# One block for context, attention, feed-forwards and retrieval, with no barrier between, and attention's late pieces directly behind their group of heads

## The edit

`prepare` becomes the class `Context`, whose pieces are a stream of their own, `p`, in the same block as the rest; the barrier is gone, and the pieces of `p` stand in each engine's list among those of attention and of the table. The context's own order changes: the queries of the core's rows now come third, before the second half of the keys, and the memory last. Attention of tile 0 waits for two pairs of context tiles, and for the queries and masks; that of tile 1 for all four pairs (`await_ready`). The first feed-forward waits for all of the context (`await_all`), since its buffers lie where the context's were; attention's buffers now have 25 KB per partition of their own. The reciprocal root of the RMS norm goes from ScalarE (Sqrt) and VectorE (reciprocal) to GpSimd (a power of -0.5). The context uses PSUM banks 5 to 7 once attention has banks 0 to 4. In `attention_parts` all late pieces that are due follow a unit, instead of one of them. Loads are issued in another order: the core's own rows third, the weights of the first feed-forward ahead of the last index arrays. Some semaphores are merged. The lists of the later streams differ in a few places. Functions of `Context` that do what those of `prepare` did are left out of this diff.

```diff
--- before.py
+++ after.py
-def give_back_semaphores(nc, free):
-
-    nc.clear_and_free_semaphores([n for n in sorted(free) if n not in nc.free_semaphores])
-    nc.all_engine_barrier()
-
-
-def prepare(nc, io, mem, g, ps):
...
+class Context:
...
+    OWN, MEM = 2, 5
+    GROUPS_OF_TILES = 6
+    TURN_BANK = (0, 1, 0, 5, 5, 7)
+    ROWS_BANK = (2, 3, 2, 6, 6)
+    V_BANK = (4, 5, 7, 5)
+    UNIT_BANK = (6, 7, 7, 5)
+    Q_BANK = (6, 7)
+    MEMORY_BANKS = (6, 7, 5, 6, 7, 5, 6, 7)
...
+    def await_ready(self, engine, t):
+
+        engine.wait_ge(self.kT_taken, self.PAIRS if t else 2)
+        engine.wait_ge(self.v_taken, self.PAIRS if t else 2)
+        if t == 0:
+            engine.wait_ge(self.qT_taken, GROUPS)
+            engine.wait_ge(self.masks_ready, 3)
+
+    def await_all(self, engine):
+
+        engine.wait_ge(self.kT_taken, self.PAIRS)
+        engine.wait_ge(self.v_taken, self.PAIRS)
+        engine.wait_ge(self.memory_by_act, 8)
+        engine.wait_ge(self.memory_by_dve, 4)
+        engine.wait_ge(self.lambda_step, 5)
...
+    def pool_root(self, pool, i):
+        pool.wait_ge(self.sumsq_ready, i + 1)
+        pool.tensor_scalar(self.mean_sq[:, i, :], self.sumsq[:, i, :], 1.0 / HALF, RMS_EPS, ALU.mult, ALU.add).then_inc(self.mean_sq_ready, 1)
+        pool.wait_ge(self.mean_sq_ready, i + 1)
+        pool.tensor_tensor(self.rroot[:, i, :], self.mean_sq[:, i, :], self.neg_half[:, :], ALU.pow).then_inc(self.rroot_ready, 1)
+
...
     def pe_scores(self, pe, t, grp, n):
         g, ps = self.g, self.ps
         self.await_slot(pe, ("attn_scores", t, grp, n))
+        if grp == 0 and n == 0:
+            g.context.await_ready(pe, t)
...
-        dve.bn_stats(self.stats[:, :], X).then_inc(self.stats_done, 1)
-        dve.wait_ge(self.stats_done, 1)
-        dve.bn_aggr(self.mean_var[:, :], self.stats[:, :]).then_inc(self.aggr_done, 1)
+        self.g.context.await_all(dve)
+        dve.bn_stats(self.stats[:, :], X).then_inc(self.moments_step, 1)
...
 INTERLEAVED = {
     "pe":
-        "a*20 x0 a x0 a x0*4 a*2 x0*2 a x0 a*2 x0 a*2 r0 a r0*2 a r0 a r0*2 x1*10 r1*6 r0*10 r1*10 r0*10 r1*10 r0*6 x0*2 r1*6 "
-        "x0 x1 x0 x1 x0*3 x1 x0 x1 x0 x1*5",
+        "p*12 a p*4 a*3 p*3 a*2 p*2 a*2 p a*2 p*2 a p*2 a p a p*2 a*5 x0 a*3 x0 a x0*3 a x0*3 a*2 x0 a*2 x0 a*2 r0 a r0*2 a r0 "
+        "a r0*2 x1*10 r1*6 r0*10 r1*9 r0 r1 r0*9 r1*10 r0*6 x0*2 r1*6 x0 x1 x0 x1 x0*3 x1 x0*2 x1*6",
     "act":
-        "a*2 l a*2 l*3 a*3 l*4 a*3 l*2 a l*2 x0 a*2 x0*2 l*4 x0*2 a*2 l*4 a x0 a r0 a l*2 r0*2 l r0 x1 r0*2 l x1*2 r0*4 x1*2 "
-        "r0*4 x1 r0*4 r1*2 r0*7 r1*4 r0*2 l*2 r1*2 r0 r1 r0 r1 l*2 r0*2 r1*4 r0*4 r1*4 r0*4 r1*5 r0 r1*2 r0*3 r1*2 r0*2 r1 r0 "
-        "r1*3 r0*4 r1*4 r0*2 r1*4 r0*2 r1*4 r0*2 r1*5 r0 r1*2 r0*3 r1*2 r0*2 r1*4 r0*2 r1*4 r0*4 r1*4 r0*5 r1 r0*2 r1*3 r0*2 "
-        "r1*9 x0*4 x1*4",
+        "p*15 a p a p*3 a p a l*4 p*2 a*3 p*2 l*2 a l*2 p*4 a*2 l*2 a l*2 x0 a*2 x0*2 l x0 l*3 x0 a*2 l*4 a x0 a r0 a r0*3 l*2 "
+        "r0 x1 r0 l*2 x1 r0*4 x1*3 r0*4 x1 r0*4 r1*2 r0*7 r1*4 r0 l r0 l r1*2 r0 r1*2 l*2 r0*3 r1*4 r0*4 r1*4 r0*4 r1*5 r0*2 "
+        "r1*2 r0*2 r1*2 r0*3 r1*4 r0*4 r1*4 r0*2 r1*4 r0*2 r1*4 r0*2 r1*5 r0*2 r1*2 r0*2 r1*2 r0*2 r1*4 r0*2 r1*4 r0*4 r1*4 "
+        "r0*5 r1 r0*2 r1*3 r0*2 r1*9 x0*4 x1*4",
     "dve":
-        "l*4 a l*4 a l*4 a x0*2 l*3 x0 l x0 a l x0 l x0 l*2 x0*3 l*3 a l r0*2 a x1 r0 x1 r0*7 l x1*2 r0*4 x1 r0 x1 r0 x1*2 r0*2 "
-        "x1 r0*4 l*2 r0*6 l r1 r0 r1*9 r0*2 r1 r0 r1*2 r0 r1*3 r0*4 r1 r0*2 r1*5 r0*6 r1*6 r0*6 r1 l r0*6 r1*2 r0 r1*8 l r1*6 "
-        "r0*2 r1*6 r0*2 r1*6 r0*6 r1 r0*6 r1*10 r0*6 r1*6 r0*6 r1*6 r0 r1*7 l x0*3 x1 x0 x1*2 x0*3 x1*4",
+        "p*17 l*2 p*5 l p l*2 p l p a l*4 a p*2 a l*2 x0 l*2 x0 l*3 x0 l a x0*2 l*3 x0 l x0*3 l*3 a l r0*2 a x1 r0*2 x1 r0*6 l "
+        "x1 r0*4 x1 r0*2 x1*2 r0 x1*2 r0*2 x1 r0*3 l*2 r0*6 l r1 r0 r1*9 r0*2 r1 r0 r1*2 r0 r1*3 r0*4 r1 r0*2 r1*5 r0*6 r1*6 "
+        "r0*6 r1 l r0*6 r1 r0 r1*9 l r1*6 r0*2 r1*6 r0*2 r1*6 r0*6 r1 l r0*6 r1*10 r0*6 r1*6 r0*6 r1*6 r0 r1*7 x0*4 x1*3 x0*2 "
+        "x1 x0 x1*3",
     "pool":
-        "l*11 x0 l*7 x0 l*5 x1 l r0*4 x1 r0*4 r1*4 l*3 r0*2 r1*2 r0*2 r1*2 l r0*4 r1*8 r0*4 r1*2 r0*2 r1*2 r0*2 r1*4 x0 x1",
+        "p*8 l*5 p l*3 p*2 l*8 x0 l*10 x0 l*6 x1 r0*4 x1 r0*4 l r1*4 l*2 r0*2 r1*2 r0*2 r1*2 l r0*4 r1*8 r0*4 r1*2 r0*2 r1*2 "
+        "r0*2 r1*4 x0 x1",
 }
+
+
+CONTEXT_ORDER = {
+    "pe":
+        "turn 0, rows 0, turn 1, values 0, rows 1, turn 2, turn_keys 0, rows 2, values 1, turn_keys 1, turn_queries 0, "
+        "turn_queries 1, turn 3, rows 3, values 3, turn 4, turn_keys 3, rows 4, values 4, turn 5, turn_keys 4, memory 0, "
+        "memory 1, memory 2, memory 3, memory 4, memory 5, memory 6, memory 7",
+    "act":
+        "turned 0, squares 0, turned 1, values 0, squares 1, turned 2, turn_keys 0, squares 2, values 1, turn_keys 1, "
+        "turn_queries 0, turn_queries 1, exps 0, turned 3, squares 3, values 3, turned 4, turn_keys 3, squares 4, values 4, "
+        "turned 5, turn_keys 4, memory 0, memory 1, memory 4, memory 5, memory 6, memory 7",
+    "dve":
+        "moments 0, normalise 0, moments 1, normalise 1, moments 2, sums 0, normalise 2, units 0, moments 3, sums 1, masks 0, units 1, "
+        "sums 2, units 2, normalise 3, moments 4, lambda_sums 0, normalise 4, lambda 0, sums 3, units 3, moments 5, "
+        "normalise 5, sums 4, units 4, memory 2, memory 3",
+    "pool":
+        "rstd 0, rstd 1, rstd 2, root 0, rstd 3, root 1, root 2, rstd 4, root 3, rstd 5, root 4",
+}
+
+
+def context_parts():
+    for engine, steps in CONTEXT_ORDER.items():
+        for step in steps.split(", "):
+            name, n = step.split()
+            yield engine, (f"ctx_{name}", int(n))
 
 
...
         yield "act", ("attn_scores", *unit)
         if i:
             yield from values(*units[i - 1])
-            if late:
+            while late:
                 yield from late.pop(0)
     yield from values(*units[-1])
     for parts in late:
...
 def lut_parts():
 
     for n in range(LutWeights.PIECES):
-        half = LutWeights.LEAVES // 2
-        if n >= LutWeights.EARLY:
-            yield "dve", ("lut_bits", n)
-            for k in range(half):
-                yield "pool", ("lut_leaf", n, k)
-                yield "act", ("lut_leaf", n, half + k)
+        if n == 0:
+            yield "dve", ("lut_differences", 0)
+        yield "dve", ("lut_bits", n)
+        on_pool = LutWeights.on_pool(n)
+        for k in range(LutWeights.LEAVES):
+            yield ("pool" if k < on_pool else "act"), ("lut_leaf", n, k)
         for k in range(1, LutWeights.BITS):
             yield "dve", ("lut_pick", n, k)
 
@@ -1292,7 +1302,7 @@
...
-    stages = Memory(nc, mem.at)
-    stages.limit = nc.sbuf_usable_end
-    free = set(nc.free_semaphores)
-    prepare(nc, io, mem, g, ps)
-    give_back_semaphores(nc, free)
-    main_stages(nc, io, stages, stages, second, g, ps, out)
+    attention = Memory(nc, mem.at)
+    work_at = mem.at + ATTENTION_BYTES
+    attention.limit = work_at
+    context, work = Memory(nc, work_at), Memory(nc, work_at)
+    context.limit = work.limit = nc.sbuf_usable_end
+    main_stages(nc, io, attention, context, work, second, g, ps, out)
```

More of the change, by code:

```diff
@@ L49 @@
 LUT = 16
+ATTENTION_BYTES = 25 * 1024 + 128
 TILE_BANKS = ((5, 6, 7), (4, 0, 1, 2, 3))
@@ L537, in leaf_of, with zero @@
         return self.leaf[k][:, :] if k else self.out[:, n * self.PIECE:(n + 1) * self.PIECE]
-    def zero(self, pool):
-        pool.memset(self.idx[:, self.ALL - C:], 0).then_inc(self.idx_zeroed, 1)
+    def zero(self, pool, filled):
+        pool.memset(self.idx[:, self.ALL - C:], 0).then_inc(filled, 1)
     def load_table(self, sp, io):
@@ L549, in load_inputs, with load_outputs @@
                      io[name].rearrange("(k p) n -> p k n", p=P)).then_inc(loaded, DMA)
-    def load_outputs(self, sp, io):
+    def load_outputs(self, sp, io, filled):
         full = HID1 // P * P
@@ L555, in load_outputs @@
           .then_inc(self.down_loaded, DMA)
-        sp.wait_ge(self.idx_zeroed, 1)
+        sp.wait_ge(filled, 3)
         sp.dma_start(down[0:HID1 - full, F1 - 1, :], io["down_idx"][full:HID1, :]).then_inc(self.down_loaded, DMA)
@@ L593, in act_leaf, with on_pool @@
            .then_inc(self.leaf_by_act, 1)
-    def on_pool(self, n):
-        return self.LEAVES if n < self.EARLY else self.LEAVES // 2
+    @classmethod
+    def on_pool(cls, n):
+        return cls.LEAVES if n < cls.EARLY else cls.LEAVES // 2
     def dve_pick(self, dve, n, k):
@@ L693, in pe_values @@
         if number == 0:
-            pe.wait_ge(g.ones_set, 1)
+            pe.wait_ge(g.filled, 2)
         if n == 0 and (t or grp):
@@ L737, in dve_turn @@
         dve.wait_ge(self.maps_done, n + 1)
+        if n == 0:
+            dve.wait_ge(self.g.context.lambda_step, 5)
         halves = self.y_maps[:, :, :].rearrange("p (b s j) d -> p b s (j d)", s=2, j=self.PAIR)
@@ L810, in dve_moments @@
```

(124 more changed lines are left out.)

685 lines of the change are left out of this document (315 added, 370 removed).

## The computation

```
x = x + diff_attention(layernorm(x))      # 8 heads; causal; q and k RMS-normalised per half head of 16
                                          # y = softmax(q1 k1) v - lambda * softmax(q2 k2) v;  y @ wo.T * 0.2
x = x + silu_ffn(layernorm(x))            # 256 -> 1024 -> 256
x = x + retrieval(layernorm(x))           # K, V = layernorm(memory) @ Wk.T, Wv.T; 8 heads, 256 memories
                                          # 3 times: xi = entmax15(xi @ K.T * beta) @ V
x = x + lut_ffn(layernorm(x))             # 256 -> 688 -> 256, weights are lut[idx], a table of 16 values
```

## The kernel as it stood

| | before |
|---|---|
| time, median of 3 runs | 279.94 us (279.61 to 280.45) |
| the profiled execution's own time | 280.34 us |
| its span (slowest core; all: 271.1 to 278.5) | 278.5 us |
| busy: PE, DVE, ACT, POOL | 204.1, 194.7, 183.2, 66.5 us |
| the chain that ended last: PE, DVE, ACT, POOL | 33%, 26%, 16%, 6% |
| DMA | 11.57 MB |

### Profiler output for the unedited kernel

How to read it: one execution, slowest core, us unless ns; L and a number is a source line. 1 busy time by engine, 2 the same in 40 slices (tenths; PEclk the granted TensorE clock), 3 DMA queues, 4 the chain that set the end, 5 groups by cost and what they waited for, 6 DMA issues and landing times.

```text
span 278.5 us, 4203 instructions; the slowest of 8 cores (271.1 to 278.5 us)
## 1 busy us (share of the span) xinstructions
PE 204.1 (73%) x1422; PEld 167.9 (60%) x1422; DVE 194.7 (70%) x512; ACT 183.2 (66%) x379; POOL 66.5 (24%) x172
## 2 busy tenths in 40 slices
PE   7699994976999989795899100887617800899996
PEld 7578853644469759594888000866407700899884
DVE  1466686265839779898898999698996999660311
ACT  2145483356377963796579999788888899982110
POOL 5411280404050450522310243412111112120100
PEclk9799996567699999999599755797965965699999
DMA  5659943600000000000000000000000000000000
GB/s 140 175 178 313 315 166 102 204 2 0 0 2 0 2 0 4 0 2 0 1 0 1 0 0 0 2 0 2 2 0 0 0 0 1 2 1 0 2 19 19
DMA packets 9061, 11.57 MB, mean 42 GB/s; under 512 B 1824, under 2 KB 7504, under 8 KB 9040
## 3 DMA queue, kind: packets, MB, share of 16 engines
q1 hardware_dynamic: 7504, 10.45, 11.8%
q10 hardware_dynamic: 1536, 0.86, 1.2%
HBM read 11.04 MB, written 0.26 MB: 41 GB/s over the span
## 4 chain that ended last, share of the span: by engine, by line
PE 33%; DVE 26%; ACT 16%; POOL 6%; issue 3%; DVEq 0%
DVE r_stats L1110 11%; ACT r_over L1091 10%; PE banks L704 5%; PE banks L674 4%; PE banks L848 4%; PE banks L1040 4%; PE banks L1160 3%; PE banks L871 3%; DVE r_top L1065 3%; PE banks L1056 3%; DVE lut_leaf L611 3%; PE banks L941 2%; DVE idx L611 2%; POOL r_nt L1151 2%; ACT probs L687 1%
## 5 line engine op out<-in xcount | busy, mean ns | idle before, releaser
L1091 ACT ACTIVATE r_over<-r_scores,r_nt 128x256 f32<-128x256 f32 x180 | 74.8, 505 | 17.0 <-POOL r_nt L1151 15.0
L1110 DVE BATCH_NORM_STATS2 r_stats<-r_over 128x6 f32<-128x512 f32 x72 | 47.0, 688 | 10.5 <-ACT r_over L1091 9.1
L1160 PE MATMUL banks<-ident,r_over 128*128 128x128 f32 x96 | 17.4, 349 | 43.2 <-ACT r_over L1091 41.3
L1160 PEld LDWEIGHTS banks<-ident,r_over 128*128 128x128 f32 x96 | 14.9, 181 | 45.7 <-issue 42.8
L687 ACT ACTIVATE probs<-banks 128x1792 f32<-128x1792 f32 (+2 forms) x12 | 17.4, 1450 | 18.8 <-PE banks L678 13.7
L1056 PE MATMUL banks<-r_K,r_xi 128*128 128x256 f32 x96 | 23.0, 386 | 6.9 <-ACT r_scores L1081 4.5
L1138 POOL TENSOR_TENSOR r_s_sq<-r_s 128x8 f32<-128x8 f32 x24 | 4.8, 198 | 93.8 <-DVE r_s L1122 93.8
L1040 PE MATMUL banks<-r_scores,r_V 128*128 128x128 f32 x192 | 25.4, 294 | 0.9 <-ACT r_scores L1166 0.9
L1040 PEld LDWEIGHTS banks<-r_scores,r_V 128*128 128x128 f32 x192 | 24.8, 212 | 1.5 <-ACT r_scores L1166 1.2
L1056 PEld LDWEIGHTS banks<-r_K,r_xi 128*128 128x128 f32 x96 | 17.4, 190 | 10.8 <-issue 5.3
L704 PE MATMUL banks<-probs,V 128*64 128x256 f32 (+3 forms) x192 | 22.8, 391 | 0.0
(11 more groups left out here) (140 smaller groups left out, 381.6 us busy)
## 6 DMA issues: line engine op xcount, KB each, us to landing
x_ctx<-in_x_ctx SPq DMA_DIRECT2D x4, 256.0 KB, 7.3
w_gate<-in_w_gate SPq DMA_DIRECT2D x1, 1024.0 KB, 11.6
w_up<-in_w_up SPq DMA_DIRECT2D x1, 1024.0 KB, 13.1
w_down<-in_w_down SPq DMA_DIRECT2D x1, 1024.0 KB, 15.7
r_wq<-in_Wq SPq DMA_DIRECT2D x1, 1024.0 KB, 6.8
r_wo<-in_Wo SPq DMA_DIRECT2D x1, 1024.0 KB, 10.8
idx<-in_gate_idx SPq DMA_DIRECT2D x1, 688.0 KB, 17.1
idx<-in_up_idx SPq DMA_DIRECT2D x1, 688.0 KB, 10.3
```

What stands on the lines that cost most here:

```text
L1091: act.activation(self.over[:, h, :], self.S[:, h, :], ACT.Relu, bias=self.vec["nt"][:, h:h + 1]).then_inc(self.act_relu, 1)
L1110: dve.bn_stats(self.stats[:, h:h + 2, :].rearrange("p a b -> p (a b)"), over[:, h:h + 2, :].rearrange("p a b -> p b a")).then_inc(self.sta ...
L1160: last = pe.transpose(self.ps[:, self.bank(*use), (h % 2 * MC + c) * P:(h % 2 * MC + c + 1) * P], self.over[:, h, c * P:(c + 1) * P], self ...
```

## Forecast, written ahead of the run

TensorE's queue was taken to bound the kernel up to 112 us, then VectorE and ScalarE to 249 us. Gains of 7 us idle time (seam included) and 4 us clock sum to 11 us, giving 269 us, range 262 to 276 us.

## Timing with the edit

The edit cost 7.2% of the run time.

The changed kernel took 310.44 us as the median of four executions (299.91 to 318.3), and the kernel before 280.19 us (279.61 to 280.48) beside it. In most executions of the changed kernel the cores of one die ran at a lower granted clock than the others, so that every ratio here goes by the executions without that, and every reading by a core of a die without it, core 7 unless said otherwise. The ratio is 1.0716 (95% interval 1.0679 to 1.0754), so the kernel became about 7% slower.

What follows compares the result with a forecast made beforehand.

Steps and rivals of the forecast that it cites:

- the cost of a root on GpSimd: Context's roots on GpSimd instead of ScalarE: said to be shorter than the gaps around them, with no size given.
- the sum: Forecast gain of 11 us: 7 us of TensorE's idle time filled and 4 us from the clock.
- Idle time of TensorE: Between 32 and 75 us, attention and context in one block fill each other's gaps: 7 of 8.9 us, seam included.
- The clock: Matmuls between 44 and 75 us ran at 0.61 to 0.62 granted; a denser queue wins 4 of 9.3 us.
- The seam between the two blocks: From ScalarE's last context copy, 42.88 us, to first score weights' load, 44.05 us: 1.2 us goes with the barrier.
- Tile 0's attention 15 us earlier, and tile 1's attention filled by its feed-forward: Output projection directly behind its group ends tile 0's attention about 15 us earlier, carrying the 11 us to retrieval; not added again.
- The strongest way to the other side: TensorE stands at ten late context pieces, 1.5 us each, eating 11 us and 4 more: 284 us; slower had 0.06.
- Late pieces directly behind their group: Tile 0's output projection no longer behind two more units; its attention ends about 15 us earlier, not added to the sum.

## Looking back

### Why the prediction was wrong

**The step that failed: the cost of a root on GpSimd.** The prediction said that roots on GpSimd instead of ScalarE are shorter than the gaps around them, without a duration, and left them out of the sum. Each took 5.43 to 5.49 us, against 0.32 us for ScalarE's Sqrt and 0.35 us for VectorE's reciprocal. All five stand on the changed kernel's chain that ended last, 27.2 us of it. This is the main cause of the measured outcome: with the five roots alone put back, the changed kernel's ratio to the one before fell from 1.0716 to 1.005 (0.998 to 1.012); with the roots alone moved to GpSimd, the kernel before rose to 1.086 (1.069 to 1.104). The trace of the kernel before had a warning. On its core 3, GpSimd's addition and power over 2 values per partition, then ScalarE's Sqrt and VectorE's reciprocal (start, length, instruction, idle before it):

```profile
11.13 0.19 POOL L208 TENSOR_TENSOR p_rstd<-p_mean_var,p_eps 128x2 f32<-128x2 f32 x1 [1.73 <-DVE p_mean_var L310]
11.40 0.69 POOL L210 TENSOR_TENSOR p_rstd<-p_rstd,p_power 128x2 f32<-128x2 f32 x1
...
14.01 0.32 ACT L244 ACTIVATE root<-sumsq,rms_eps 128x32 f32<-128x32 f32 x1 [0.75 <-DVE sumsq L322]
...
14.53 0.35 DVE L327 RECIPROCAL rroot<-root 128x32 f32<-128x32 f32 x1
```

An estimate from the first two rows, with the difference of 0.50 us paid for every two values, is 16 x 0.50 + 0.19 = 8.2 us for 32 values. It is too high, but far above the 0.7 us that VectorE at most waited for a root in the kernel before. "GPSIMD Engine Reference" of the Trainium skill names about 2.6 cycles per element for an addition of two tensors and advises VectorE for elementwise work (section "3.1 Elementwise"). This case has no power on VectorE to set beside that advice, and the power does not go by that rate: the multiply-add over 32 values took 0.22 us on GpSimd, and the power 25 times as long.

**Idle time of TensorE.** The prediction counted on one block filling 7 of the 8.9 us in which TensorE is idle between 32 and 75 us (core 3). This term was not there even with cheap roots. Stages of the changed kernel with its roots back on ScalarE and VectorE, core 7, cut as for the kernel before (16 us, first scores, attention of tile 0, its feed-forward):

```profile
core 7: us, PE busy (x) PEld busy (x) DVE busy (x) ACT busy (x) POOL busy (x), PEclk, DMA share, GB/s
0.00:16.00 16.00, 10.34 (x50) 9.03 (x51) 4.20 (x16) 2.48 (x4) 6.71 (x28) 0.89 0.61 164
16.00:28.40 12.40, 9.50 (x55) 7.80 (x53) 9.42 (x34) 7.69 (x15) 1.31 (x4) 1.00 0.98 327
28.40:65.60 37.20, 32.14 (x261) 23.60 (x262) 23.20 (x59) 26.99 (x38) 15.16 (x19) 0.86 0.38 119
65.60:94.50 28.90, 28.52 (x292) 20.51 (x293) 22.75 (x53) 21.86 (x27) 7.96 (x11) 1.00 0.00 1
```

Idle until tile 0's first feed-forward is added: 5.66 + 2.90 + 5.06 + 0.38 = 14.00 us here, and 2.59 + 3.15 + 7.09 + 0.53 = 13.36 us in the kernel before. After 16 us the merge did win 2.4 us. Before 16 us it lost 3.1 us. Over all eight cores the mean to the same point is 14.46 us here and 15.34 us before, so the merge won 0.9 of the 7 us. On core 7 the first transposed tiles are copied at 11.0 us (11.8 us in the changed kernel) instead of 9.5 us: ScalarE issues two more transfers first, and its first table load, which ran at 2.28 us before, now comes behind all its issues, at 9.7 us (10.5 us in the changed kernel). The first context rows also reached VectorE later here, at 6.1 instead of 4.2 us. What either is worth was not tried alone.

**The clock.** The prediction expected a denser queue to win 4 us by a higher clock. The number held on core 7 with the roots back: TensorE was busy for 80.5 us to the same point instead of 84.8 us, 4.3 us less, with a clock of 0.86 instead of 0.66 in tile 0's attention. But in the kernel before that stretch (41.6 to 77.0 us) ran at 0.66 on cores 1, 3, 4 and 7 alone and at 0.86 to 0.90 on the other four. On the first four the busy time fell from 84.8 to 79.5 us on average, on the others it rose from 78.6 to 79.2 us. The same queue had either clock there, so that its density was the cause is not shown. The kernel before also reaches such clocks by itself: with every core at a mean of 0.875 or more over the span, one execution took 275.2 us.

**The seam between the two blocks, 1.2 us within the 8.9.** The barrier is gone, but its share can't be told apart in these runs.

**Tile 0's attention 15 us earlier, and tile 1's attention filled by its feed-forward.** This was to carry the gain to the retrieval, beyond the sum. With the roots back it was 77.0 - 65.6 = 11.4 us earlier. Most of this was given back at once: tile 0's feed-forward then took 28.9 us instead of 21.2 us. TensorE is busy for 28.5 of these, with 292 matmuls instead of 216, since the pieces of tile 1's attention that had run before it now run within it. Cutting one of the eight table pieces, which VectorE has to pick in that stretch, did not shorten it (28.8 us). But a full TensorE is not the only limit: with attention's late pieces spread over the units again, the stretch had 216 matmuls and took 29.1 us, 6.4 of them a wait of TensorE for VectorE, whose list has table pieces first. The prediction had said that the earlier end does not add to the sum, and that came out, but not that most of it is given back before the retrieval.

**The strongest way to the other side** was that TensorE stands at about ten late context pieces until VectorE and GpSimd, busy with the table's leaves, serve it. In the changed kernel TensorE waited 21.8 us for keys and queries, but only 9.4 us of that at late pieces, in two places (1.6 and 7.8 us). Before the longer one, 7.8 us of the chain, from 57.7 to 65.6 us, are mostly leaves and picks of the table between two powers, so this way did play a part there. It did not do it alone: with cheap roots, in the same places of the same queue, the wait for late keys was 1.8 us, and that for all keys and queries 3.6 us.

**Late pieces directly behind their group** help within the merged lists: spread over the units again, with cheap roots, the kernel took 290.9 and 291.1 us instead of 276.1 to 279.9 us. The lists were made for the early order, so this is not the worth of the early order by itself.

In sum, of the 11 us forecast, the merge without the power won nothing that can be measured in the time (ratio 1.005), and the power, which the sum had at nothing, cost 18.6 us by the ratios. The merge without the power also has 3.8 us of table loads on its chain, which the changed kernel does not have.

### What to carry to other kernels

When an operation moves to another engine, price it there from a row of the same operation, and scale it by elements, before asking whether it hides; a small first instance (0.69 us for two values) says little by itself of a wide one (5.43 us for 32). Then ask who stands behind it: the root feeds keys, queries and all scores, and five of five were waited for. When two stages are merged, compare the idle time of the bounding engine over both stages together, since a stage that ends 11 us earlier may only hand its work to the next.

### What the runs showed of the hardware

GpSimd's power goes up by about 0.16 us for each value per partition (0.70 us for 2, 5.43 us for 32), while its multiply-add over the same 32 values takes 0.22 us. A table load of ScalarE takes 1.28 us each time that Sqrt and Exp alternate. The changed kernel left TensorE idle for 13.2 of the 26.9 us between 16 and 42.9 us on core 7, and its granted clock was 0.75 of the full 2.4 GHz there, against 1.00 in the kernel before, where it was idle for 3.2 of 25.6 us. Behind a wait of 3.0 us, eight projections took 3.29 us at a granted clock of 0.55 (25.0 to 28.2 us), and the next eight of the same size 1.89 us at 1.00 (28.2 to 30.1 us): here an idle wait was followed by slower matmuls.
